# A second buffer for transposed attention squares, row fills behind the first write, and batch work and the last step put in another order

## What was changed

- *A second buffer.* `squares` is `quads` and the first 896 columns of x. From pair 4 on head 1's transpose writes the second. One semaphore per head (`put0`, `put1`) takes the place of `put`, and `transpose_top` waits for the write of the same buffer. Pair 62's head 1 is read into a third piece of x, so its read needs no wait for the pair before; the expert rows that later lie there wait for `pv`.
- *SP's order.* Head 0's write comes ahead of `between`, head 1's behind it. The fills are three per step in steps 2 to 12.
- *Scatter.* Two of the four row scatters of a batch stay at the end of a7, two go to the end of the next a0; the last one in the attention steps stays whole.
- *Batch work on VectorE.* `token_numbers` goes to a2, `gate_of` to a6 k = 1, `place` to a6 k = 5, `limits` and `route` to a7 k = 1.
- *The last step.* VectorE's head 1 q comes ahead of the scores, the two transposes after k = 0 and 3 instead of 3 and 7; POOL's low q of head 1 goes behind the divides of pair 62.
- *After it.* Another order of free banks, the last weighted sums in the two score banks, the projection of pair 61 behind three transposes and that of pair 62 between the halves of the last weighted sum, the last division ahead of `low_o`. The semaphore `csum` becomes a fifth count of `scr`.

```diff
+        squares = [quads[:, :], xf[:, 0:HIGH]]
...
-        free = [*trb, *prb, *scb]
+        free = [trb[1], *prb, *scb, trb[0]]
...
-        half_o = [otb, scb[1]]
+        half_o = scb
...
-        def top_of(par, h):
-
-            return top[:, 2 if h else par, :]
+        def top_of(j, h):
+
+            return xf[:, 2 * HIGH:3 * HIGH] if (j, h) == (NJ - 2, 1) else top[:, 2 if h else j % 2, :]
+
+        def squares_of(j, h):
+
+            return squares[h if j > 3 else 0]
...
                 sp.wait_ge(s["tq"], 2 * j + h + 1)
                 wait(sp, f"got{h}", 64 * j)
-                sp.dma_start(moved[h], quads[:, :]).then_inc(s["put"], 16)
-
-            def get_quads(j, par, h):
-
-                sp.wait_ge(s["put"], 16 * (2 * j + h + 1))
-                wait(sp, "pv", j - 1 + h)
+                sp.dma_start(moved[h], squares_of(j, h)).then_inc(s[f"put{h}"], 16)
+
+            def get_quads(j, h):
+
+                sp.wait_ge(s[f"put{h}"], 16 * (j + 1))
+                wait(sp, "pv", j - 1 + (h if j < NJ - 2 else 0))
...
-                if b == 0 and a in (2, 3, 4):
-                    open_rows(4 * (a - 2), 4 * (a - 1))
+                if 2 <= 8 * b + a < 13:
+                    open_rows(3 * (8 * b + a - 2), min(3 * (8 * b + a - 1), 32))
...
-                if b == 1 and a < 5:
-                    open_rows(12 + 4 * a, 16 + 4 * a)
...
                 if j > 1:
-                    get_quads(j - 2, par, 0)
-                    get_quads(j - 2, par, 1)
+                    get_quads(j - 2, 0)
+                    get_quads(j - 2, 1)
+                if j > 0:
+                    put_quads(j - 1, 0)
                 between(b, a)
                 if j > 0:
-                    put_quads(j - 1, 0)
                     put_quads(j - 1, 1)
...
+            sp.wait_ge(s["pv"], NJ - 1)
...
                 end = last and a == PAIRS - 1
-                if j > 0:
+                if j > 0 and not end:
                     low_q(j, 1)
...
                     divide_low(j - 1, 1 - par, 1)
+                if end:
+                    low_q(j, 1)
...
                 if not first and a == 7:
-                    scatter(b, range(QT))
+                    scatter(b, range(QT) if last else (0, 1))
+                if b > 1 and a == 0:
+                    scatter(b - 1, (2, 3))
...
-            project_out(NJ - 3, PAIRS - 3)
             pe.wait_ge(s["prx"], B - 1)
-            pe.wait_ge(s["evB"], 2 * (NJ - 1))
             for i in range(3):
                 transpose_group(free[i], NJ - 1, 1, 0, i, GROUPS[i])
+            project_out(NJ - 3, PAIRS - 3)
             weighted(NJ - 2, 0, 8 * B)
...
-            project_out(NJ - 2, PAIRS - 2)
...
-            pe.wait_ge(s["ol"], NJ - 1)
...
                 last.then_inc(s["pv"], 1)
+                if i == 0:
+                    project_out(NJ - 2, PAIRS - 2)
...
-                wait(dve, "put", 16 * (2 * j + h))
-                dve.transpose(quads[:, :].rearrange("p (c n w) -> p n c w", c=4, n=NT),
+                if h == 0:
+                    wait(dve, "put1" if j < 5 else "put0", 16 * j)
+                elif j < 4:
+                    dve.wait_ge(s["put0"], 16 * (j + 1))
+                else:
+                    dve.wait_ge(s["put1"], 16 * j)
+                dve.transpose(squares_of(j, h).rearrange("p (c n w) -> p n c w", c=4, n=NT),
...
-                if (a, k) == (1, 2):
+                if (a, k) == (2, 2):
                     token_numbers(b)
...
-                if (a, k) == (6, 3):
+                if (a, k) == (6, 1):
                     gate_of(b)
+                if (a, k) == (6, 5):
+                    place(b)
+                if (a, k) == (7, 1):
                     limits(b)
-                if (a, k) == (6, 7):
-                    place(b)
                     route(b)
...
+                if not after:
+                    evac_q(j, a, 1)
                 for k in range(8):
                     scores(j, par, k)
-                    if k == 0 and before:
+                    if k == 0 and before and after:
                         evac_q(j, a, 1)
...
-                    if k == 3 and before:
+                    if before and k == (3 if after else 0):
                         transpose_top(j - 1, 1 - par, 0)
-                    if k == 7 and before:
+                    if before and k == (7 if after else 3):
                         transpose_top(j - 1, 1 - par, 1)
...
+            divide_last()
             low_o(NJ - 3)
-            divide_last()
```

More of the change, by code:

```diff
@@ L199, in program @@
         names = ("ident vd consts open small wall0 wall1 wall2 w_v ktab kxt wlq x0 x1 wmod wmodb misc b2 wo zero "
-                 "e_silu silu wg_mm bias klt klp flp x0b xr va0 rs0 xn0 t_x0 hn0 vh0 ql0 whp modR xtl xtb bga scr csum wgc fhi flo whi wlo wlo_k mod_mm modT mev mrow modb gates "
+                 "e_silu silu wg_mm bias klt klp flp x0b xr va0 rs0 xn0 t_x0 hn0 vh0 ql0 whp modR xtl xtb bga scr wgc fhi flo whi wlo wlo_k mod_mm modT mev mrow modb gates "
                  "rst1 rs1 xn t_x hn vhi vlo hld wv qh ql kl kt wos ol x2t t_a t_s nmr "
[1 row of a table removed]
[1 row of a table added]
                  "dch pch va1 va2 x2 rst2 rs2 xh h2a h2 lt le lg lge lm lex oh gate gg pre prx idx scat filled x2st "
@@ L415, in step @@
                 if j > 1:
-                    get_quads(j - 2, par, 0)
-                    get_quads(j - 2, par, 1)
+                    get_quads(j - 2, 0)
+                    get_quads(j - 2, 1)
+                if j > 0:
+                    put_quads(j - 1, 0)
                 between(b, a)
                 if j > 0:
-                    put_quads(j - 1, 0)
                     put_quads(j - 1, 1)
             batches(turn)
-            get_quads(NJ - 2, 0, 0)
-            get_quads(NJ - 2, 0, 1)
+            get_quads(NJ - 2, 0)
+            get_quads(NJ - 2, 1)
+            sp.wait_ge(s["pv"], NJ - 1)
             sp.wait_ge(s["scat"], 64 * (B - 1))
@@ L824, in evac_last @@
                 if h:
-                    act.wait_ge(s["put"], 16 * 2 * (NJ - 1))
+                    act.wait_ge(s["put0"], 16 * (NJ - 1))
                 act.activation(group_last(h, g), source[:, 0:GW[g]], ACT.Copy)\
@@ L947, in _ @@
                 high_w1(i, 16)
-                act.wait_ge(s["pv"], NJ + i)
+                waits(act, ("pv", NJ + i), ("op", NJ - 1))
                 act.activation(ohi[:, half], half_o[i][:, half], ACT.Copy, scale=C_QKV * C_OUT).then_inc(s["oe"], 1)
@@ L1155, in weighted @@
                     for h in range(2):
-                        blocks = top_of(par, h).rearrange("p (i n w) -> p n i w", i=4, n=NT)
+                        blocks = top_of(j, h).rearrange("p (i n w) -> p n i w", i=4, n=NT)
                         if k <= LOW:
@@ L1194, in column_sums @@
                 pe.wait_ge(s["hn"], 2)
-                pe.matmul(xtb[:, 0:2 * B * E], ones32, scaled, start=True, stop=True).then_inc(s["csum"], 1)
+                pe.matmul(xtb[:, 0:2 * B * E], ones32, scaled, start=True, stop=True).then_inc(s["scr"], 1)
             def logits_t(b):
@@ L1606, in evac_last @@
                 if h:
-                    dve.wait_ge(s["put"], 16 * 2 * (NJ - 1))
+                    dve.wait_ge(s["put0"], 16 * (NJ - 1))
                 else:
@@ L1786, in gate_weights @@
                     return
-                dve.wait_ge(s["csum"], 1)
-                dve.wait_ge(s["scr"], 4)
+                dve.wait_ge(s["scr"], 5)
                 dve.scalar_tensor_tensor(wgc[:, :, 0:E], spread(xtb[:, 0:B * E]), -1.0 / D, spread(scaled[:, 0:B * E]),
```

2 lines of the change are left out of this document (1 added, 1 removed), and 2 rows, old and new, of the table names.

## The program it belongs to

```python
h = layernorm(x) * (1 + ca) + sa
q, k, v = einsum('bsx,xAnh->Abnsh', h, w)              # 8 batches, 16 heads, 512 x 64
a = einsum('bnqh,bnkh->bnqk', q + q_bias, k) * h ** -0.5 + relative_causal(pos_scores)
a = softmax(where(tril, a, NEG_INF))
x = x + ga * (einsum('bnqk,bnkh->bqnh', a, v) @ out_kernel + out_bias)
h = layernorm(x) * (1 + cb) + sb
score = softmax(h @ Wg + bg); gate = max(score); idx = argmax(score)
pos = running count of tokens per expert; keep = pos < 256
buf[idx, pos] = h                                      # scatter of rows
y = relu(buf @ W1 + b1) @ W2 + b2                      # per expert
x = x + gb * where(keep, y[idx, pos] * gate, 0)
```

## Where the time went without the edit

| | |
|---|---|
| time, median of 3 runs | 851.92 us (849.86 to 853.15) |
| the profiled execution | 850.76 us, of which the span of the trace is 849.0 us |
| busy: TensorE, VectorE | 793.6 us (93%), 705.0 us (83%) |
| busy: ScalarE, POOL | 621.6 us (73%), 587.0 us (69%) |
| mean granted TensorE clock | 0.986 of full speed |
| attention steps | from 14 to 758 us of the span; the experts from 785 us on |
| DMA | 157.09 MB, 185 GB/s on the mean |

### Its profile

How to read it: one execution, slowest core, us unless ns; L and a number is a source line. 1 busy time by engine, 2 the same in 40 slices (tenths; PEclk the granted TensorE clock), 3 DMA queues, 4 the chain that set the end, 5 groups by cost and what they waited for, 6 DMA issues and landing times. The chain is left out here.

```text
span 849.0 us, 18099 instructions
## 1 busy us (share of the span) xinstructions
PE 793.6 (93%) x5153; PEld 622.0 (73%) x5153; DVE 705.0 (83%) x2051; ACT 621.6 (73%) x1822; POOL 587.0 (69%) x863
## 2 busy tenths in 40 slices
PE   8898898989999899999999999999999999878997
PEld 5667576766777677777777777767777777656997
DVE  6797677779888889899889988898889888975575
ACT  5786576767788678877788778877887788753564
POOL 5775355666687777787778777777878765762465
PEclk9999999999999999999999999999999999999999
DMA  8266575675566665554655565655555556556781
GB/s 287 90 200 186 168 223 184 205 224 153 196 196 205 184 208 176 177 188 155 200 164 184 166 201 174 186 162 178 172 180 161 187 174 187 167 186 198 234 289 45
DMA packets 117795, 157.09 MB, mean 185 GB/s; under 512 B 13974, under 2 KB 93703, under 8 KB 117440
## 3 DMA queue, kind: packets, MB, share of 16 engines
q1 hardware_dynamic: 114336, 149.74, 56.0%
q0 software_dynamic: 3072, 5.94, 1.9%
q10 hardware_dynamic: 288, 0.26, 0.1%
HBM read 83.73 MB, written 74.63 MB: 187 GB/s over the span
## 5 line engine op out<-in xcount | busy, mean ns | idle before, releaser
L810 ACT ACTIVATE prob<-srow,nmax 128x512 f32<-128x512 f32 (+3 forms) x512 | 282.4, 553 | 28.2 <-DVE nmax L1590 27.9
L604 POOL TENSOR_SCALAR prob<-prob,rsum 128x512 f32<-128x512 f32 x508 | 263.0, 538 | 37.7 <-DVE rsum L1614 36.2
L1590 DVE CUSTOM_DVE_ANT_0 srow<-bank,consts 128x512 f32<-128x512 f32 (+3 forms) x512 | 235.0, 482 | 47.1 <-issue 43.3
L597 POOL TENSOR_TENSOR qlo<-qx,qhi 128x384 fp32r<-128x384 f32 x127 | 129.1, 1017 | 149.5 <-ACT qhi L777 149.4
L1598 DVE STREAM_TRANSPOSE quads<-prob 128x896 f32<-128x896 f32 x126 | 139.3, 1106 | 33.8 <-DMA moved<-quads 33.2
L777 ACT ACTIVATE qhi<-qx 128x384 fp32r<-128x384 f32 x128 | 66.4, 519 | 110.8 <-DVE qx L1621 110.6
L1119 PE MATMUL bank<-khi,qhi 128*128 128x512 f32 (+2 forms) x384 | 138.2, 360 | 8.6 <-POOL qlo L597 5.5
L1119 PE MATMUL bank<-klo,qhi 128*128 128x512 f32 (+2 forms) x384 | 130.2, 339 | 0.0
L1119 PE MATMUL bank<-khi,qlo 128*128 128x512 f32 (+2 forms) x384 | 130.0, 339 | 0.0
L1119 PEld LDWEIGHTS bank<-khi,qhi 128*128 128x128 f32 x384 | 72.3, 188 | 44.1 <-POOL qlo L597 10.0
L1621 DVE SCALAR_TENSOR_TENSOR qx<-bank,qbias,consts 128x512 f32<-128x512 f32 x128 | 95.9, 749 | 8.5 <-PE bank L1116 4.3
(11 more groups left out here) (280 smaller groups left out, 1604.0 us busy)
## 6 DMA issues: line engine op xcount, KB each, us to landing
moved<-quads SPq DMA_DIRECT2D x126, 448.0 KB
top<-moved SPq DMA_DIRECT2D x504, 112.0 KB, 2.8
xbuf<-fill SPq DMA_DIRECT2D x32, 192.5 KB, 3.5
x<-xbuf SPq DMA_DIRECT2D x13, 385.0 KB, 5.1
raw<-in_w SPq DMA_DIRECT2D x16, 256.0 KB, 4.1
prob<-in_w SPq DMA_DIRECT2D x16, 256.0 KB, 5.2
h2T<-in_xt SPq DMA_DIRECT2D x8, 256.0 KB, 3.3
out<-row SPq DMA_DIRECT2D x8, 256.0 KB, 3.0
```

The costliest lines, as they stand in the source:

```text
L597: gp.tensor_tensor(qlo[:, h, :], qx[:, h, P:S], qhi[:, h, :], ALU.subtract).then_inc(s["ql"], 1)
L604: end = gp.tensor_scalar(part, part, rsum[:, par, 4 * h + q:4 * h + q + 1], 1.0, ALU.mult, ALU.mult)
L810: act.activation(prob[:, par, h, QOFF[q]:QOFF[q] + P * (q + 1)], srow[:, k % 4, 0:P * (q + 1)], ACT.Exp, bias=nmax[:, par, k:k + 1], scale ...
L1590: dve.tensor_tensor_reduce(out=srow[:, k % 4, 0:w], in0=scb[k % 2][:, 0:w], in1=mask[:, S - w:S], scale=-1.0, scalar=BIG, op0=ALU.add, op1 ...
```

## On the chip

The kernel now needs 3.0% less time.

The changed kernel takes 824.66 us, median of nine runs (821.20 to 829.56), against 851.26 for ten runs of the kernel before: a ratio of 0.9695, 95% interval 0.9666 to 0.9724. The profiled execution took 823.58 us, with a span of 821.5; before it was 850.76 and 849.0. TensorE is now busy for 95% of the span.

The account below looks back on a forecast made before the run. TensorE sets the pace, delayed in early batches by VectorE's 33.2 us wait for the squares' write. Terms: 27.8 + 5.6 + 0 + 2 - 4.5 = 30.9 us off 850.76, 819.9; runs' median 1.16 higher, so 821 us, range 809 to 838.

Parts of the forecast that it names:

- second square and order, without the backlog: Batches 0 to 2: VectorE's wait for the squares' write goes, steps fall to TensorE's 10.51 us; 27.8 us gained.
- backlog of fills and spreads: SP's queue, steps 6 to 8: transfers between the two writes delay head 1's reads; 4.5 us lost, bounds 0 and 9.
- scatter in halves: a0 of batches 2 to 7: both halves hidden on POOL, 0.93 us gained in each, 5.6 in all.
- batch work: a7: Limits and route moved into a7 on VectorE: 0, the same work later; bounds 4.4 us gained or 5.6 lost.
- a6 of batches 2 and 3: Step a6: no gain counted, since the low k that makes it late is not touched.
- last step and end: Step 63 and after: last read some 2.5 us earlier, TensorE's step about 1 later; 2 us gained, bounds -1 and 5.
- Rival 1: SP's queue late in every step with fills, head 1's reads overrunning their slack: 838 us; chance 0.14.
- Rival 4: Head 1's write and reads become the pace in most steps, kernel slower, 881 us at 1 us per step; chance 0.06.
- Rival 2: SP's queue has no backlog at all, fills and spreads drain at 316 GB/s: 816.5 us; chance 0.13.
- Rival 3: VectorE's transpose waits for POOL's division or the exponents instead; three quarters of 27.8 us stay: 842 us; chance 0.06.
- The estimate that they would be cheaper there: Limits and route in a7, where POOL is less busy than in a6: time some 3 us lower.
- a6 stays near 12.8: Sign of being right: step a6 keeps its length of near 12.8 us.

Follow-up runs that it names:

- experiment 9: Changed kernel with fills of three rows in steps 2 to 5, none beside the spreads, four in 8 to 12: 821.89 us.
- experiment 1: Changed kernel with one buffer of transposed squares for every pair up to 61, new queue order kept: 826.51 us.
- experiment 2: Changed kernel with its two buffers of squares, but sync queue and fills in the order of the kernel before: 824.28 us.
- experiment 3: Changed kernel with one buffer of squares and also the old order of sync queue and fills: 848.06 us.
- experiment 8: Changed kernel with the eight spreads issued two in each of steps 6 to 9 instead of four in two steps: 823.81 us.
- experiment 4: Changed kernel with each batch's scatter whole at the end of a7 and nothing in a0: 832.49 us.
- experiment 6: Changed kernel with limits and route at k = 5 of a7 in place of k = 1: 814.20 us.
- experiment 7: Changed kernel with POOL's modulation put behind its division of the low queries in a5: 816.23 us.
- experiment 11: Changed kernel with limits and route at k = 5 of a7, modulation behind its division, and fills paused beside the spreads, together: 805.52 us.
- experiment 12: Changed kernel with later limits and route, later modulation and paused fills, and one buffer of squares up to pair 61: 805.57 us.

## Afterwards

### Why the prediction was right, and where it was not

The forecast was 821 us and 30.9 off the profiled execution; measured are 824.66 and 27.2 (850.76 - 823.58), inside the range. Term by term, from the step lengths of the two traces:

| term | forecast | measured |
|---|---|---|
| second square and order, without the backlog | -27.8 | -26.2 |
| backlog of fills and spreads | +4.5 | +2.6 (experiment 9) |
| scatter in halves | -5.6 | -5.0 |
| batch work: a7 | 0 | +3.7 |
| a6 of batches 2 and 3 | 0 | -2.6 |
| last step and end | -2 | +0.8 |

The first line is 9.2 (batch 0's end) + 11.4 (batch 1, whose a7 lost 0.7) + 3.0 (batch 2, 4.2 less 0.6 in a0 and 1.3 of luck in a6, plus 0.7 lost in a7) = 23.6, and 2.6 of backlog. What the table leaves out (batch 7's a6, mostly) is about 1 us of gain. Measured lengths are of one profiled execution each. That the total came within 4 us owes something to luck: the misses in a7 (3.7), at the end (2.8) and in the first line (1.6) are partly offset by the short a6 (2.6) and a smaller backlog (1.9).

*Second square and first write ahead.* The size was right: the wait of the earlier trace rows was the loss, and the steps fell to TensorE's own 10.5. The cause was told as one edit with the other as a help for pairs 0 to 3. Experiments 1 to 3 show that each alone takes nearly all: here the number was right and the account of the cause incomplete. The prediction never asked what the order would do alone, though its own row had the answer: a write with nothing ahead lands in 2.85 us, and the transposes are about four apart. It forecast 89 to 91 us for batch 1, and 91.91 came, for the backlog in step 8 and the longer a7.

*The backlog.* The wait was forecast in step 7 or 8 at 2 to 4 us and is there, 0.70 and 1.92. The charge of 4.5 allowed for a doubling and a fall of the clock; neither came, and the plain 2.1 us of the working was nearer. Rivals 1 and 4 fall with it: TensorE waits for a read in two steps only. Rival 2 falls too, as fills and spreads did not drain in time. Rival 3 falls, for TensorE runs at its own pace in batch 0's end and of VectorE's waits only those for the exponents grew by much, from 5.2 us to 10.7, against 33.2 gone.
The rule cited there from the Trainium skill ("DMA: Bandwidth & Descriptors", Queues, rings and completion order) is that each engine takes descriptors in ring order. Experiments 8 and 9 agree: thinner spreads among the same fills move the wait, and fills taken out of those steps remove 2.6 us. They do not show the order itself, for transfers that only shared the engines' time (0.93 of it in step 7) would give the same.

*Scatter.* a0 fell by 0.84 to 0.89 in batches 3 to 7, 0.64 in batch 2; experiment 4 gives it back. Right.

*Batch work.* This is the step that failed in size: "I take 0: the same work later" stands at +3.7, between the bounds. The loss has the form that the forecast feared, limits and route ahead of the scores that k = 4 waits for. It brought a7 to 11.93, just under the 12 that the forecast named as a sign of being wrong. The price of the moved instructions was mis-sized: 1.5 us together in a7, against 0.97 in a6 of the kernel before (0.14, 0.67 and 0.16). The estimate that they would be cheaper there, by the Trainium skill ("GPSIMD Engine Reference", Key points), used POOL's busy share of the step, 6.94 us against 10.61. What counts is how much is left of the POOL instruction that one starts inside: in the divides the three take 0.61, 0.51 and 0.42 us and each ends with the divide that ran at its start, and in experiment 6 the first two take 0.13 and 0.16 outside. That the two engines contend agrees with that section of the Trainium skill; the inference from the busy share was mine, and the runs refute it. Experiment 6 changed the place and the price at once, so how much of a7's loss is the price and how much the place ahead of k = 4 is not shown.
The same contention sits in a6. "a6 stays near 12.8" held in five batches (12.7 to 13.1); in batches 2 and 3 it is 11.5 because POOL's product did not hold line 1722 there, as experiment 7 confirms. These 2.6 us are luck: experiments 1, 2, 4, 6 and 9 leave this place as it is, and no batch of theirs has the short length.

*Last step and end.* Forecast -2, measured +0.8. The wait of 2.6 us for the read is gone in the changed kernel; where the clock stays up, 0.4 to 0.6 us of it are left in six of seven kernels. The step was to end 1 us later for TensorE; the gaps are there (0.93, 0.86 and 0.77 us behind row maxima), but from the third one on the clock was at its lower level, so that the stretch took 26.02 us. Experiment 2 has the same three gaps to 0.01 us, stays at 1.00 and takes 24.05; its end from step 63 on is 1.9 us shorter than before (99.6 against 101.5). So the forecast of -2 holds where the clock stays up, and its lower bound, a loss of 1, took in the other case. The fall of the clock in this step is what the forecast left out, and these 2 us can stand in any difference between two single executions here.

### What to carry to other kernels

Where an edit holds two remedies for one wait, price each alone: a buffer and an earlier place in the queue were worth 23.8 and 21.6 us apart and 23.4 together, so one of them was enough. Small instructions of VectorE were priced here by what was left of the GpSimd instruction that they started inside, not by GpSimd's busy share of the step; look in the timelines for two that end together. Here two such shifts and a gap in the fills gave 19 us more (824.7 to 805.5) than the change as it was made.

### What was not expected of the hardware

A VectorE instruction of 64 elements per partition took 0.27 us or 1.53 to 1.55 beside the same GpSimd product, and its lead over that product does not tell which: 0.15 to 0.17 us in both cases in the changed kernel, which had five long ones and two short. With the product one division later (experiments 7, 11 and 12) it took 0.27 to 0.30 in all 21 batches. The 128x4 instructions that started inside a GpSimd divide ended with it, after 0.4 to 0.6 us instead of 0.13 to 0.17. A divide also runs when the 64-element one starts, but ends 0.2 us later, so whether it holds that one too cannot be read from 0.27 us. What decides between the two lengths is open; it is worth 1.3 us of the step.

TensorE's clock differed after the same gaps. In step 63 of the changed kernel it stood still for 0.93, 0.86 and 0.77 us, ran 128x512 matmuls in 0.39 us until then and in 0.63 after; in experiment 2 it stood still for the same three times and went on at 0.39. Of the twelve kernels with the changed order of this step (in four of them limits and route stand elsewhere) seven kept the upper level there, with 23.2 to 24.2 us from its start to the last weighted sum, and five did not (0.87, 25.7 to 26.0). What decides between the two is open; it is worth 2 us here.
